# Softmax row-sum broadcast in latent attention: one 8-row transpose and eight row DMAs replaced by four 2-row transposes and two DMAs

### What is the reference?

```python
q_lat = jnp.einsum('bhsd,hdr->bhsr', q_nope, wuk)
scores = jnp.einsum('bhsr,btr->bhst', q_lat, c_kv) + jnp.einsum('bhsd,btd->bhst', q_rope, k_rope[:, 0])
scores = scores / jnp.sqrt(jnp.float32(DN + DR))
scores = jnp.where(causal, scores, jnp.finfo(scores.dtype).min)
probs = jax.nn.softmax(scores, axis=-1)
out_lat = jnp.einsum('bhst,btr->bhsr', probs, c_kv)
out = jnp.einsum('bhsr,hdr->bhsd', out_lat, wuv)
out = out.transpose(0, 2, 1, 3).reshape(b, s, H * DV)
return out @ w_out
```

### What was edited?

`sums` turns `rinv` of half g (128 x 8, a column for each query tile and head) with four transposes of two columns each, in place of one transpose of eight. The result is 2 x 512 (a row for each head) and not 8 x 128. The copy into `rT` is 2 x 512, and two DMAs, one for each head, spread a row of 512 over 64 partitions, in place of eight with a row of 128. `rb` holds the same numbers in the same places.

```diff
-        rinv, rT, rb = al.sb("rinv", [P, 2, ST]), al.sb("rT", [ST, 2, P]), al.sb("rb", [P, S])
+        rinv, rT, rb = al.sb("rinv", [P, 2, ST]), al.sb("rT", [2, S]), al.sb("rb", [P, S])
...
-        SUMS = 16 * ST
...
                 def sums(rnd, p, g):        # SyncE
 
                     sp.wait_ge(mb_read[0], reads(rnd, "sums", g))
-                    for i in range(4):
-                        cols = slice(g * BANK + i * P, g * BANK + (i + 1) * P)
-                        for e in range(2):
-                            n = 2 * i + e
-                            sp.dma_start(rb[64 * e:64 * e + 64, cols],
-                                         rT[n:n + 1, g, :].unsqueeze(1).to_broadcast([1, 64, P])).then_inc(rb_in[g], 16)
+                    half = slice(g * BANK, (g + 1) * BANK)
+                    for e in range(2):
+                        sp.dma_start(rb[64 * e:64 * e + 64, half],
+                                     rT[e:e + 1, half].unsqueeze(1).to_broadcast([1, 64, BANK])).then_inc(rb_in[g], 16)
...
                     pe.wait_ge(inv, 2 * p + g + 1)
                     bank_free(rnd, "sums", g)
-                    pe.transpose(mb[0][0:ST, 0:P], rinv[:, g, :], keep.ident[:]).then_inc(turned_ok, 1)
+                    for i in range(4):
+                        last = pe.transpose(mb[0][0:2, i * P:(i + 1) * P], rinv[:, g, 2 * i:2 * i + 2], keep.ident[:])
+                    last.then_inc(turned_ok, 1)
...
                 def sums(rnd, p, g):        # VectorE
                     dve.wait_ge(turned_ok, 2 * p + g + 1)
-                    from_one(dve, rb_in[g], SUMS * p)
-                    dve.tensor_copy(rT[:, g, :], mb[0][0:ST, 0:P]).then_inc(mb_read[0], 1)
+                    from_one(dve, rb_in[g], 32 * p)
+                    dve.tensor_copy(rT[:, g * BANK:(g + 1) * BANK], mb[0][0:2, :]).then_inc(mb_read[0], 1)
 
                 def values(rnd, p, k):
                     g = 0 if k == 0 else 1
                     dve.wait_ge(pv, 2 * p + g + 1)
-                    dve.wait_ge(rb_in[g], SUMS * (p + 1))
+                    dve.wait_ge(rb_in[g], 32 * (p + 1))
```

More of the change, by code:

```diff
@@ L696, in after @@
                     act.wait_ge(mb_read[1], reads_before(PAIRS, 1))
-                    act.copy(rb[:, BANK:S], mb[0][:]).then_inc(rb_in[1], SUMS)
+                    act.copy(rb[:, BANK:S], mb[0][:]).then_inc(rb_in[1], 32)
                     keep.n1.root(act, 0, 4, 0)
@@ L804, in after @@
                     dve.wait_ge(pv, 2 * PAIRS)
-                    dve.wait_ge(rb_in[1], SUMS * PAIRS)
+                    dve.wait_ge(rb_in[1], 32 * PAIRS)
                     dve.wait_ge(olat_l, 2 * PAIRS - 2)
```

### What does the profiler show before the change?

The page is one execution under the profiler, slowest core; times in us unless marked ns, Lnnn a source line. Parts: engine busy times, 40 slices in busy tenths (PEclk is TensorE's granted clock), DMA queues, the critical chain, the costliest instruction groups (busy, mean ns, idle before and its releaser), DMA issues. The chain is left out here.

```text
span 1515.1 us, 23953 instructions
## 1 busy us (share of the span) xinstructions
PE 1431.2 (94%) x8208; PEld 1010.9 (67%) x8208; DVE 889.8 (59%) x1361; ACT 812.1 (54%) x1731; POOL 534.1 (35%) x495
## 2 busy tenths in 40 slices
PE   5799999999999999999978987999999999999996
PEld 4566776776777676677646864555555568888885
DVE  4345554555554445555567636766666427767867
ACT  3556765666666565676534322555565665332433
POOL 0234444433445433444033134404131014444442
PEclk9799999999999999999989998999999999999998
DMA  5243334333324323333410045433435033000000
GB/s 188 69 50 44 40 50 53 34 49 39 42 47 53 38 46 48 42 39 41 88 56 1 1 56 71 68 47 58 56 51 103 40 114 123 1 1 1 1 28 28
DMA packets 61664, 75.89 MB, mean 50 GB/s; under 512 B 20640, under 2 KB 42144, under 8 KB 60704
## 3 DMA queue, kind: packets, MB, share of 16 engines
q1 hardware_dynamic: 57248, 64.55, 24.6%
q0 software_dynamic: 4352, 10.49, 5.0%
HBM read 42.49 MB, written 2.10 MB: 29 GB/s over the span
## 5 line engine op out<-in xcount | busy, mean ns | idle before, releaser
L738 DVE TENSOR_REDUCE nmax<-sc 128x1 f32<-128x128 f32 (+7 forms) x256 | 193.0, 754 | 181.1 <-PE sc L485 180.4
L1630 ACT ACTIVATE l_probs<-l_banks 128x512 f32<-128x512 f32 (+3 forms) x366 | 165.8, 495 | 134.1 <-PE l_banks L1574 82.9
L1670 DVE TENSOR_REDUCE pm<-l_sm 128x2 f32<-128x1024 f32 (+1 forms) x192 | 178.5, 956 | 97.3 <-PE l_sm L1544 61.5
L666 ACT COPY pt<-tb 128x512 f32<-128x512 f32 (+3 forms) x256 | 129.4, 505 | 194.8 <-PE tb L499 191.8
L658 ACT ACTIVATE probs<-sc,nmax 128x128 f32<-128x128 f32 (+7 forms) x256 | 190.4, 744 | 31.8 <-DVE nmax L738 28.4
L499 PE MATMUL tb<-ident,probs 128*128 128x128 f32 x1152 | 173.4, 276 | 1.8 <-ACT pt L666 1.1
L78 PE MATMUL sc<-k_h,q_h 128*128 128x512 f32 (+4 forms) x384 | 144.4, 376 | 8.1 <-DVE q_l L762 7.4
L1571 PE MATMUL l_banks<-qk_bufs 128*128 128x512 f32 (+3 forms) x366 | 135.1, 411 | 0.8 <-ACT l_probs L1630 0.4
L521 PE MATMUL mb<-pt,ckv 128*64 128x512 f32 (+2 forms) x736 | 131.7, 493 | 2.1 <-DVE x_tok L732 0.2
L78 PE MATMUL sc<-k_l,q_h 128*128 128x512 f32 (+4 forms) x384 | 132.1, 344 | 0.0
L78 PE MATMUL sc<-k_h,q_l 128*128 128x512 f32 (+4 forms) x384 | 131.5, 342 | 0.0
(11 more groups left out here) (287 smaller groups left out, 3089.7 us busy)
## 6 DMA issues: line engine op xcount, KB each, us to landing
gated_late<-in_gated SPq DMA_DIRECT2D x11, 768.0 KB, 14.4
wout<-in_w_out SPq DMA_DIRECT2D x16, 512.0 KB, 4.5
late<-late SPq DMA_DIRECT2D x128, 64.0 KB, 2.0
rb<-rT SPq DMA_DIRECT2D x248, 32.0 KB, 4.5
qk_bufs<-late SPq DMA_DIRECT2D x96, 64.0 KB, 5.9
qk_bufs<-late POOLq DMA_DIRECT2D x96, 64.0 KB, 7.0
nope_t<-in_nope_by_dim SPq DMA_DIRECT2D x16, 192.0 KB, 3.9
late<-in_gated SPq DMA_DIRECT2D x3, 768.0 KB, 7.9
```

The costliest lines, as they stand in the source:

```text
L666: act.copy(pt[i // 4][:, e, j0:j0 + nb, (i % 4) * P:(i % 4 + 1) * P], tb[TB[g]][:, 0:nb, :]).then_inc(pt_act, 1)
L738: dve.tensor_reduce(nmax[:, n % 4:n % 4 + 1], row, axes, ALU.max, negate=True).then_inc(negmax, 1)
L1630: act.activation(probs[(NC * g + c) % RING][:, h, 0:w], e_slot(g, n)[:, 0:w], ACT.Exp).then_inc(exped, 1)
L1670: dve.tensor_reduce(pm[g % 2][:, :, s, i, half], slot(("m", g, n))[:, :, 0:w], AX.X, ALU.max, negate=True).then_inc(freed, 1)
```

### How long did it take before?

| | |
|---|---|
| time, median of 3 runs | 1517.86 us (1517.3 to 1519.23) |
| the profiled execution, its own time | 1517.3 us |
| its span in the profile | 1515.1 us |
| latent attention (69 to 770 us of the span): TensorE busy | 696.05 of 701 us, granted clock 1.00 |
| the same stretch: VectorE, ScalarE, GpSimd busy | 368.38, 436.46, 284.58 us |
| DMA issues `rb<-rT` | 248, 4.5 us each from issue to landing |
| copies `rT<-mb` | 31, 268 ns each |

### Faster or slower?

Change in run time: +1.4%.

| | before | after |
|---|---|---|
| time, median of the runs | 1517.58 us (1517.22 to 1519.23, 4 runs) | 1539.82 us (1539.36 to 1541.0, 4 runs) |
| ratio after to before | | 1.0139, 95% interval 1.0122 to 1.0155 |
| span of the profiled execution | 1515.1 us | 1538.2 us |
| tail of the latent attention begins (its first output matmul) | 760.47 us | 779.48 us |

The kernel got 22 us slower. (The ratio is taken over more runs, 13 of the changed kernel, and isn't the quotient of the two medians.) In the profiled executions the tail of the latent attention begins 19.0 us later; 1.1 us of this lie ahead of its first scores, whose last matmul starts at 56.12 us before and at 57.20 after, so 17.9 us are lost in the attention itself.

The account below looks back on a forecast made before the run. The prediction took TensorE to bound the latent attention (busy 696.05 of 701 us). Added transposes, 10.2 us at most and partly absorbed, left about +5.7 us, with copy and DMAs at about nothing: 1523.4 us, range 1517.5 to 1528.5.

Parts of the forecast that it names:

- three more transposes for each half: Latent attention's sums: added transposes cost TensorE 0.33 us each sums, 10.2 us at most, about +5.7 us after absorption.
- the part absorbed: Behind the sums of step 1, TensorE's 4.5 us wait for VectorE's addition takes up part of the added transposes.
- The longer copy stays off the path: Copy into rT: about 0.4 us more VectorE time for each sums, off the path given 0.84 us idle behind it.
- Six fewer DMAs for each half: Spreading into rb: removes most of VectorE's 13.9 us wait, worth nothing, perhaps 0.5 us through an earlier lower part.
- VectorE has slack: Latent attention: VectorE, busy 368.38 us, waits for TensorE's scores before and after, so its rb wait is worth nothing.
- The other side as it was told: VectorE's 13.9 us wait delays exponentials and TensorE; half returns, transposes hide in gaps: about 1513 us; faster by over 0.2%: 0.08.

### Why was the prediction wrong?

The main cause: after the change all DMAs that spread the inverse sums read partitions 0 and 1 of SBUF, where before they read partitions 0 to 7. Partitions 0 to 3 give about 27 GB/s together, however the read is cut into DMAs, so the 256 KB of a half took 9.7 us. Before they took 8.6, at the same rate but for one half microsecond, at the change from partition 3 to 4, where two DMAs ran side by side. With the longer copy this extra 1 us used up VectorE's reserve, and TensorE had to wait. The number that shows it: with the transposes and the copy widened and the eight DMAs reading eight partitions the kernel ran at 1.0038 of the time before; with the four of these DMAs that read partitions 4 to 7 pointed to 0 to 3, and nothing else touched, at 1.0139, which is the changed kernel's own ratio.

**TensorE bounds the stage, and three more transposes for each half cost it about 5.7 us, a part being absorbed: right.** With them alone the kernel took 1526.6 us against 1522.19, about 4.4 us more. By the traces a round got 0.45 us longer: 0.34 and 0.32 us in the two steps with a transpose group, less 0.19 in the step behind the first, where the values product no longer waits for VectorE's addition. So the part absorbed was about 3 us, not 4.5. One transpose more costs 0.11 us of TensorE's time whether its weights are 8 or 2 columns wide.

**The longer copy stays off the path: right.** It took 0.67 us and not 0.27. Adding it moved the ratio from 1.0026 to 1.0038, where the intervals overlap, and by the traces a round is 0.45 us longer than before with it or without it.

**Six fewer DMAs for each half remove most of VectorE's 13.9 us wait for the spread sums, which is worth 0 to 0.5 us: wrong, and this is the step that failed.** What the sum had at nothing cost some 15 us. The step took the DMAs' number for what makes the data late. The 256 KB were the same before and after, and the rate was set by the reads from SBUF. The trace of the kernel before had it. Between 344 and 347 us and around 348 us, with the eight DMAs of 32 KB under way, the windows view has

```profile
344.00:347.00 3.00, 3.00 (x20) 2.12 (x18) 2.47 (x5) 1.48 (x4) 2.85 (x3) 1.00 0.70 28
347.70:348.20 0.50, 0.50 (x4) 0.38 (x3) 0.00 (x0) 0.50 (x3) 0.00 (x0) 1.00 0.88 104
```

28 GB/s in the last column, with 16 DMA engines, and 104 GB/s in the one half microsecond in which the reads pass from partition 3 to 4; merging the rows into partitions 0 and 1 removed that. (That this burst is more than twice 28 isn't explained by any run.) The wait rose to 71.4 us. Cutting the two DMAs of the changed kernel into eight again left its ratio at 1.0139. The Trainium skill, page "SBUF — State Buffer", section on the DMA port swizzle, puts partitions 0 to 3 on one of 16 ports and 4 to 7 on another, and gives 27.2 GB/s for a port. The runs agree: two or four source partitions out of 0 to 3 gave 26 to 27 GB/s, and sending the same eight rows in the order 0, 4, 1, 5 and so on gave 49 GB/s.

**VectorE has slack, so its wait for the sums is worth nothing: right for the 13.9 us before, wrong for the wait after.** The slack was small: 0.55 us between the product and the next scores in the round shown. The sums came about 0.33 us later by the transposes, 0.4 us by the copy and 1.0 us by the stream. The first delays TensorE's scores as well, the second fitted in (1.0038 with both); the third didn't, and each round then lost about 0.5 us of TensorE time at this place. With the wait taken away from the changed kernel, its slow stream kept, the kernel took 1527.48 us, ratio 1.0038: some 15 us are lost through this one wait.

**The other side as it was told (faster, since shortening the wait gives time back): its mechanism was a real one, but there was nothing to give back.** VectorE's wait does reach the exponentials and TensorE, once it grows. In the kernel before it cost nothing that a run shows: with the wide copy and the permuted DMAs, where the wait is zero, the kernel took 1527.14 us in one run against 1527.77 with a wait of 21.1 us.

The traces bear this out round by round. The table compares, with the kernel before, the start of the last score matmul of each of the 256 steps: how much longer a round got (mean of rounds 2 to 15), how much of that lies between the last two steps of the round, behind the first half's product with the sums, and how much longer the attention got from the first of these matmuls to the last (700.2 us before).

| kernel | a round, us | of it between steps 14 and 15 | attention, us |
|---|---|---|---|
| three more transposes alone | +0.45 | 0.00 | +7.3 |
| with the 512-wide copy of eight rows | +0.45 | 0.00 | +8.1 |
| the same, rows 4 to 7 read from partitions 0 to 3 | +1.22 | +0.75 | +22.7 |
| the same, rows in the order 0, 4, 1, 5 and so on | +0.45 | 0.00 | +6.1 |
| the changed kernel | +0.95 | +0.51 | +17.9 |
| the changed kernel, eight DMAs | +1.20 | +0.74 | +22.6 |
| the changed kernel, no wait for the sums | +0.45 | 0.00 | +5.9 |

So in rounds 2 to 15 the late sums cost TensorE time at this one place; those of the second half, late as well, cost nothing there. In the changed kernel the late sums cost 17.9 - 5.9 = 12.0 us: 7.1 in these 14 rounds, the rest in the first round and the last, whose steps are filled otherwise. With its DMAs cut into eight they cost 16.6 us (a half's sums landed 11.4 us after the copy and not 11.2), with only the source partitions changed 14.6. The ratios say about 15. A few microseconds less for two DMAs than for eight is thus all that the traces show in favour of fewer DMAs, and the times don't show it.

What stays open is the stage behind the attention. From the start of the tail to a fixed group of matmuls there, it took 72.2 us in the profile before and 72.3 with the wide copy, where the granted clock of its first 20 us was 0.99, and 75.9 to 76.3 us in the other six profiles, slow kernels and quick ones, where it was 0.92 to 0.94. This difference of 4 us goes with the clock and isn't tied to the change by any run; why the clock was lower isn't known.

### What carries over to other kernels?

A DMA that spreads a few rows over many partitions can be bounded by where it reads, as here: put the source rows into different groups of four partitions, or at least issue the DMAs so that neighbours in the queue read different groups, before counting DMAs. Divide bytes by time for the transfer that an engine waits for, in the trace of before: a steady rate (here 28 GB/s) far under what all 16 engines move elsewhere (376 GB/s from 352 to 353 us of the same trace) says that something narrower than the queue sets the pace. And a wait that costs nothing has a reserve of a certain size; measure it (here 0.55 us) before something is put ahead of what ends it.

### What did the runs show of the hardware?

- SBUF source partitions 0 and 1, or 0 to 3, feed a broadcasting DMA stream at 26 to 27 GB/s, with packets of 512 or 2048 bytes alike. Eight DMAs from partitions 0 to 7 in order: 256 KB in 8.6 us. The same with 0 to 3 and 4 to 7 alternating: 5.7 us (49 GB/s inside the stream), and each lands 2.8 us after its issue, not 4.5.
- Reads of DMAs that follow each other on one queue overlapped where their sources were in different groups of four partitions (0 to 3, 4 to 7). In order, only the change from partition 3 to 4 gave it (104 GB/s for half a microsecond, 28 before it), worth about 1 us, and this one microsecond made the difference of some 15 us in the kernel. More than two groups weren't tried.
- A transpose with 128 columns moving cost 0.11 us behind another, with weights of 128, 8 or 2 columns.
